# B projected in one pass with the step size, copied and turned by transposes, in an AdaLN, state-space and mixture-of-experts kernel

**Profile.** The page is one execution under the profiler, slowest core; times in us unless marked ns, Lnnn a source line. Parts: engine busy times, 40 slices in busy tenths (PEclk is TensorE's granted clock), DMA queues, the critical chain, the costliest instruction groups (busy, mean ns, idle before and its releaser), DMA issues.

```text
span 468.8 us, 9434 instructions
## 1 busy us (share of the span) xinstructions
PE 455.6 (97%) x2157; PEld 359.1 (77%) x2157; DVE 385.1 (82%) x1137; ACT 376.1 (80%) x747; POOL 361.5 (77%) x293
## 2 busy tenths in 40 slices
PE   7968999999999999999999999999999999999996
PEld 6766777778777778777877778777877778878884
DVE  5887878899898898999889998899899976955452
ACT  3645589879997789879997889878997889889884
POOL 2184396797877887787977897788977898979995
PEclk9996899999999999999999999999999999999999
DMA  7950096629663687539763677439763796469840
GB/s 173 244 169 14 15 240 183 159 84 244 184 182 107 164 207 192 144 95 240 184 185 90 184 192 194 146 105 237 184 174 91 200 245 167 132 164 245 223 123 22
DMA packets 45402, 76.50 MB, mean 163 GB/s; under 512 B 14513, under 2 KB 29121, under 8 KB 45377
## 3 DMA queue, kind: packets, MB, share of 16 engines
q1 hardware_dynamic: 40384, 74.77, 61.8%
q10 hardware_dynamic: 4992, 1.45, 1.5%
HBM read 73.05 MB, written 3.15 MB: 163 GB/s over the span
## 4 chain that ended last, share of the span: by engine, by line
PE 87%; DVE 5%; DMA 3%; ACT 2%; issue 1%; POOL 1%; SPq 1%; POOLq 0%; DVEq 0%; ACTq 0%
PE down_ps L1398 13%; PE down_ps L1401 12%; PE up_ps L1384 12%; PE down_ps L1399 12%; PE up_ps L1385 12%; PE up_ps L1388 12%; PE T_ps L1284 2%; PE Q_ps L1339 2%; DMA cw_b<-cw_d 1%; PE Q_ps L1314 1%; PE T_ps L1297 1%; PE Q_ps L1324 1%; DMA x_sb<-in_L_attn_x 1%; PE Q_ps L1284 1%; PE Q_ps L1305 1%
## 5 line engine op out<-in xcount | busy, mean ns | idle before, releaser
L414 POOL TENSOR_TENSOR g_lo<-g_ring,g_hi 128x512 fp32r<-128x512 f32 x256 | 328.6, 1308 | 70.9 <-ACT g_hi L529 68.1
L941 DVE TENSOR_TENSOR g_ring<-up_ps,cw_b 128x512 f32<-128x512 f32 x256 | 168.8, 683 | 48.0 <-ACT up_ps L517 26.0
L529 ACT CAST g_hi<-g_ring 128x512 fp32r<-128x512 f32 x256 | 156.9, 613 | 19.4 <-PE down_ps L1401 11.9
L517 ACT ACTIVATE up_ps<-up_ps 128x512 f32<-128x512 f32 x256 | 149.9, 586 | 3.9 <-PE up_ps L1388 1.9
L1398 PE MATMUL down_ps<-g_hi,down_lo 128*128 128x512 f32 x256 | 106.4, 416 | 0.0
L1401 PE MATMUL down_ps<-g_lo,down_hi 128*128 128x512 f32 x256 | 101.5, 397 | 0.4 <-POOL g_lo L414 0.3
L1399 PE MATMUL down_ps<-g_hi,down_hi 128*128 128x512 f32 x256 | 101.0, 395 | 0.0
L1384 PE MATMUL up_ps<-h_hi,up_lo 128*128 128x512 f32 x249 | 99.5, 400 | 0.1
L1385 PE MATMUL up_ps<-h_hi,up_hi 128*128 128x512 f32 x249 | 98.9, 397 | 0.0
L1388 PE MATMUL up_ps<-h_lo,up_hi 128*128 128x512 f32 x249 | 98.9, 397 | 0.0
L1398 PEld LDWEIGHTS down_ps<-g_hi,down_lo 128*128 128x128 f32 x256 | 48.2, 188 | 14.4 <-issue 4.7
(11 more groups left out here) (270 smaller groups left out, 519.4 us busy)
## 6 DMA issues: line engine op xcount, KB each, us to landing
cw_b<-cw_d SPq DMA_DIRECT2D x252, 256.0 KB, 4.3
stage<-in_L_ffn_W_down SPq DMA_DIRECT2D x4, 512.0 KB, 3.7
x_sb<-in_L_attn_x SPq DMA_DIRECT2D x7, 256.0 KB, 4.9
out<-out_sb SPq DMA_DIRECT2D x7, 256.0 KB, 4.1
stage<-in_L_ffn_W_up ACTq DMA_DIRECT2D x4, 256.0 KB, 5.4
stage<-in_L_ffn_W_up SPq DMA_DIRECT2D x4, 256.0 KB, 5.1
cw_d<-cw_T SPq DMA_DIRECT2D x16, 64.0 KB, 2.1
wmod_sb<-in_L_wmod SPq DMA_DIRECT2D x1, 384.0 KB, 3.9
```

The source lines that it names most:

```text
L414: nc.gpsimd.tensor_tensor(g_lo[:, half_slot(ch)], g_ring[:, place_of(ch)], g_hi[:, half_slot(ch)].bitcast(fp32), ALU.subtract).then_inc(lo ...
L517: nc.scalar.activation(up_ps[slot(ch)][:], up_ps[slot(ch)][:], ACT.Silu).then_inc(s_done, 1)
L529: nc.scalar.copy(g_hi[:, half_slot(ch)], g_ring[:, place_of(ch)]).then_inc(hi_done, 1)
L941: nc.vector.tensor_tensor(g_ring[:, place_of(ch)], up_ps[slot(ch)][:], cw_b[:, q % SLOTS, place * GT:(place + 1) * GT], ALU.mult).then_inc ...
```

**Starting point.**

- median time of 3 runs: 469.54 us
- the profiled execution: time, span: 470.64 us, 468.8 us
- busy: PE, VectorE, ScalarE, GpSimd: 97%, 82%, 80%, 77%
- chain that ended last, by engine: PE 87%, DVE 5%, DMA 3%, ACT 2%
- idle of PE before L1384, L1385, L1388, L1398, L1399: 0.1, 0.0, 0.0, 0.0, 0.0 us in all
- granted TensorE clock, mean: 0.984
- a chunk in the loop with nothing between (L1401 at 226.90, next at 228.30): 1.40 us, six matmul starts
- ScalarE's copy of 128x256 out of PSUM (L495): 0.38 us

**Computes.**

```python
h = layernorm(x) * (1 + ca) + sa                  # modulation from silu(c) @ wmod
# state-space part, x being h
B_t   = einsum('bld,nd->bln', x, WB) + bB
Delta = softplus(einsum('bld,nd->bln', x, Wd) + bd)     # one step size per token
dA = exp(A * Delta);  dB = (dA - 1) / (A + EPS) * B_t
conv = cumprod(dA);   Ct = shift(conv)
z = dB / (Ct + EPS);  s = cumsum(z);  Y = (Ct * Ct * s) @ Wo.T + bo
x = x + ga * Y
h = layernorm(x) * (1 + cb) + sb
# experts
w   = sigmoid(top 8 of h @ centroids.T), normalised
out = silu(h @ Ws_up) @ Ws_down + sum over experts of w * (silu(h @ W_up) @ W_down)
x = x + gb * out
```

**Patch.** In the loop, B is computed in the same matmuls as the step size: Wd stands as column 65 beside WB_T, and the four matmuls with h1T as the stationary operand now give B and the step-size argument with the tokens on the partitions. ScalarE reads the step size from every 65th column as before and then copies B to SBUF (B_tok); two transposes turn it, where project_B stood. The turned tile needs the pairs of token tiles (0 and 2, 1 and 3) side by side, so the step sizes and B are kept in that order (step_place). spread turns the step sizes by two transposes of 128x128 in place of four matmuls with the identity, in the loop and ahead of it. norm2 waits for the copy of B instead of the step size, as both read T_ps. Groups 0 and 1 keep project_step and project_B.

```diff
--- before.py
+++ after.py
@@ -88,10 +88,10 @@
         dsh_lo = sb("dsh_lo", [P, P], r32)
 
         WB_sb = sb("WB_sb", [N, D])
-        Wd_sb = sb("Wd_sb", [D, 1])
         Wo_sb = sb("Wo_sb", [P, 2, N])
         cent_sb = sb("cent_sb", [E, D])
-        WB_T = sb("WB_T", [D, N])
+        WBd_T = sb("WBd_T", [D, N + 1])
+        WB_T, Wd_sb = WBd_T[:, 0:N], WBd_T[:, N:N + 1]
         Wo_T = sb("Wo_T", [P, D])
         cent_T = sb("cent_T", [D, E])
         bB_sb = sb("bB_sb", [P, 1])
@@ -121,6 +121,7 @@
         xn1 = sb("xn1", [P, TL, D])
         xn2 = sb("xn2", [P, TL, D])
         h1T = sb("h1T", [D, GT])
+        B_tok = sb("B_tok", [P, TL, N])
         sp = sb("sp", [P, 5, TL])
         delta_b = sb("delta_b", [P, TL, N])
         n_sb = sb("n_sb", [P, S])
@@ -204,6 +205,7 @@
         up_done, s_done, g_done, gsh_done, hi_done, lo_done, down_done = (sem(n) for n in (
             "up_done", "s_done", "g_done", "gsh_done", "hi_done", "lo_done", "down_done"))
         shared_lo_done = sem("shared_lo_done")
+        tok_done = sem("tok_done")
         first_ps, first_done, rate_read = sem("first_ps"), sem("first_done"), sem("rate_read")
 
         def need(eng, s, value):
@@ -222,6 +224,10 @@
         def ring_down(g, ch):
 
             return chunks(g, ch - GRING) if ch > GRING else chunks(g - 1, NR + ch - GRING)
+
+        def step_place(t):
+
+            return t % (TL // 2) * 2 + t // (TL // 2)
 
         def slot(ch):
             return (ch - 1) % RING
@@ -279,7 +285,7 @@
                 sync.dma_start(wk[h * N:(h + 1) * N, 0:1], A_log.rearrange("(n o) -> n o", o=1)).then_inc(A_in, 16)
             sync.dma_start(x_sb[:, 1], x_v[1]).then_inc(x_in[1], 16)
             sync.dma_start(WB_sb[:], WB).then_inc(WB_in, 16)
-            sync.dma_start(Wd_sb[:], Wd.rearrange("o d -> d o")).then_inc(Wd_in, 16)
+            sync.dma_start(Wd_sb, Wd.rearrange("o d -> d o")).then_inc(Wd_in, 16)
             sync.dma_start(bd_sb[:], bd.rearrange("(o n) -> o n", o=1).broadcast_to([P, 1])).then_inc(bd_in, 16)
             for h in range(2):
                 sync.dma_start(bB_sb[h * N:(h + 1) * N, :], bB.rearrange("(n o) -> n o", o=1)).then_inc(bB_in, 16)
@@ -449,15 +455,23 @@
                 need(act, b_ps, g)
                 modulate(h1T, (bank, bank), CA, SA, g, h1_done)
 
-            def step_size(g, bank=T_ps):
+            def step_size(g, bank=T_ps, z=None):
 
                 act.wait_ge(d_ps, g + 1)
+                z = bank[:, 0:TL] if z is None else z
                 size = sp[:, 1] if bank is T_ps else bank[:, TL:2 * TL]
-                nc.scalar.activation(size, bank[:, 0:TL], ACT.Abs, bias=bd_sb[:, 0:1]).then_inc(z_done, 1)
-                nc.scalar.activation(sp[:, 0], bank[:, 0:TL], ACT.Relu, bias=bd_sb[:, 0:1])
+                nc.scalar.activation(size, z, ACT.Abs, bias=bd_sb[:, 0:1]).then_inc(z_done, 1)
+                nc.scalar.activation(sp[:, 0], z, ACT.Relu, bias=bd_sb[:, 0:1])
                 act.wait_ge(z_done, g + 1)
                 nc.scalar.activation(sp[:, 2], size, ACT.Silu, scale=-1.0,
                                      bias=minus_one[:, 0:1]).then_inc(sps_done, 1)
+
+            def step_size_and_B(g):
+
+                both = T_ps[:, 0:TL * (N + 1)].rearrange("p (t k) -> p t k", k=N + 1)
+                step_size(g, z=both[:, :, N])
+                act.wait_ge(b_ps, g)
+                nc.scalar.copy(B_tok[:], both[:, :, 0:N]).then_inc(tok_done, 1)
 
             def rates(g, bank=Q_ps):
 
@@ -645,7 +659,7 @@
                     if not last and j == ahead["norm1"]:
                         norm1(g + 2)
                     if not last and j == ahead["step_size"]:
-                        step_size(g + 2)
+                        step_size_and_B(g + 2)
                     if not last and j == ahead["rates"]:
                         rates(g + 2)
                     if j == ACT_FINISH:
@@ -1143,7 +1157,7 @@
             moments1_a(1)
             moments1_b(1)
             dve.wait_ge(wT_ps, 1)
-            nc.vector.tensor_copy(WB_T[:], up_ps[0][:, 0:N]).then_inc(wT_done, 1)
+            nc.vector.tensor_copy(WB_T, up_ps[0][:, 0:N]).then_inc(wT_done, 1)
             dve.wait_ge(xn1_done, TL)
             deviations1_a(1)
             deviations1_b(1)
@@ -1294,25 +1308,44 @@
                 for t in range(TL):
                     if bank is not T_ps:
                         tile_wait(h1_done, 2, g, t)
-                    last = nc.tensor.matmul(bank[:, t:t + 1], h1T[:, t * P:(t + 1) * P], Wd_sb[:], start=True, stop=True)
+                    place = step_place(t)
+                    last = nc.tensor.matmul(bank[:, place:place + 1], h1T[:, t * P:(t + 1) * P], Wd_sb,
+                                            start=True, stop=True)
                 last.then_inc(d_ps, 1)
+
+            def project(g):
+
+                pe.wait_ge(h1_done, 2 * g + 2)
+                for t in range(TL):
+                    place = step_place(t)
+                    last = nc.tensor.matmul(T_ps[:, place * (N + 1):(place + 1) * (N + 1)], h1T[:, t * P:(t + 1) * P],
+                                            WBd_T[:], start=True, stop=True)
+                last.then_inc(d_ps, 1)
+
+            def turn_B(g):
+
+                pe.wait_ge(tok_done, g - 1)
+                pe.wait_ge(aff_read, g)
+                for u in range(TL // 2):
+                    last = nc.tensor.transpose(Q_ps[:, u * P:(u + 1) * P],
+                                               B_tok[:, 2 * u:2 * u + 2].rearrange("p h n -> p (h n)"), ident[:])
+                last.then_inc(b_ps, 1)
 
             def project_B(g, bank=Q_ps):
 
                 if bank is Q_ps:
                     need(pe, aff_read, g)
                 for half in range(2):
-                    last = nc.tensor.matmul(bank[half * N:(half + 1) * N, 0:S], WB_T[:],
+                    last = nc.tensor.matmul(bank[half * N:(half + 1) * N, 0:S], WB_T,
                                             h1T[:, half * S:(half + 1) * S], start=True, stop=True)
                 last.then_inc(b_ps, 1)
 
             def spread(g, bank=Q_ps):
 
                 pe.wait_ge(delta_done, g + 1)
-                for t in range(TL):
-                    half, col = t // (TL // 2), S + t % (TL // 2) * P
-                    last = nc.tensor.matmul(bank[half * N:(half + 1) * N, col:col + P], delta_b[:, t], ident[:],
-                                            start=True, stop=True)
+                for u in range(TL // 2):
+                    last = nc.tensor.transpose(bank[:, S + u * P:S + (u + 1) * P],
+                                               delta_b[:, 2 * u:2 * u + 2].rearrange("p h n -> p (h n)"), ident[:])
                 last.then_inc(delta_ps, 1)
 
             def state_out(g):
@@ -1330,7 +1363,7 @@
 
             def norm2(g, states=True):
                 if states:
-                    pe.wait_ge(sps_done, g + 2)
+                    pe.wait_ge(tok_done, g)
                 transpose_tiles(T_ps, lambda t: xn2[:, t], xn2_done, TL, g).then_inc(xn2_ps, 1)
 
             def affinities(g):
@@ -1502,9 +1535,9 @@
                     if not last and j == ahead["norm1"]:
                         norm1(g + 2)
                     if not last and j == ahead["project_step"]:
-                        project_step(g + 2)
+                        project(g + 2)
                     if not last and j == ahead["project_B"]:
-                        project_B(g + 2)
+                        turn_B(g + 2)
                     if not last and j == ahead["spread"]:
                         spread(g + 2)
                     if j == PE_FINISH:
```

**Forecast.** The prediction took TensorE to bound the kernel. Per group 0.55 + 0.57 - 0.05 = 1.07 us, six groups 6.4 us, plus 0.1 us ahead of the loop: 469.54 - 6.5 = 463.0 us, range 461.2 to 465.8.

**After the run.** New time over old: 0.984, so faster.

The changed kernel takes 462.39 us (median of 4 runs, 460.89 to 462.76) against 469.41 us for the kernel before beside it: 7.0 us less, ratio 0.984 with a 95% interval of 0.9807 to 0.9873. The profiled execution took 460.89 us.

What follows compares the result with a forecast made beforehand.

Steps and rivals of the forecast that it cites:

- TensorE's full queue: In the loop: TensorE, busy 97% of the span, meets almost no wait; what leaves its queue leaves the time, if feeders keep up.
- Two transposes save 0.55 us a group for B and 0.57 us for spread: TensorE, per group: two transposes at 0.23 us replace project_B at 0.78 us and spread's eight passes at 0.80 us.
- 65 columns in place of 1 in the step-size matmuls, +0.05 us: TensorE's step-size matmuls, per group: the wider output adds 0.05 us, from affinities' 1.00 us against 0.95 us.
- ScalarE's copy of B is absorbed: ScalarE, per group: the 0.38 us copy out of PSUM delays g_hi and the silus but should not delay TensorE.
- The feared outcome: ScalarE's delay passes through VectorE's weighing to up's buffers; TensorE stalls about 1.6 us a group: 472.5 us; slower given 0.04.
- norm2, which needs the bank that the copy reads, comes some 2 us after the copy: At norm2's wait in the loop: tok_done was said to come some 2 us before norm2 wants T_ps.
- The two spreads ahead of the loop shorten waits mostly, 0.1 us: Ahead of the loop: the two spreads get shorter, mostly in waits, and were given 0.1 us.
- The sum was 6.4 us for the loop: Groups 2 to 7 in the loop: six times 1.07 us a group, 6.4 us saved.

**Why the prediction was right.**

The kernel was said to take 463.0 us, 6.5 us less, and took 462.39 us, 7.0 us less (ratio 0.984, interval 0.9807 to 0.9873).

**The main cause** is time taken out of TensorE's full queue: a group's projection, turning of B and spread (the turning of the step sizes) cost 2.47 us of it before and 1.36 us after, and the period of a group in the loop fell from 52.1 to 51.0 us. Six groups of 1.1 us are 6.6 us. The stretch of the loop that has none of these pieces took 49.2 us in both kernels. With the step sizes turned by transposes alone the kernel took 464.32 us (468.69 us before the change, beside it; period 51.5 us); with the new B alone it took 465.84 us (period 51.5 us). The parts, 4.4 and 2.9 us, add up to the whole within the measurement.

- **Two transposes save 0.55 us a group for B and 0.57 us for spread.** Both right, and to the hundredth: each place, from the last full matmul ahead to the second behind, takes 0.69 us after, against 1.24 and 1.26 us. The costs came from starts of the full matmuls around a piece, and that of two transposes from route, the piece that turns the routing weights by two transposes of the same size. The busy times would have misled: 0.65 us for B's matmuls and 0.38 us for two transposes make a gain of 0.27 us, half of the true one, as the last matmul's record runs on under the next.
- **65 columns in place of 1 in the step-size matmuls, +0.05 us.** Right in kind, and less: 1.36 against 1.35 us between the full matmuls. Here, unlike in the other terms, the prediction took the lengths of records (1.00 us for affinities, the like with 64 columns, against 0.95 us) and not starts; by starts affinities takes 1.37 us (239.14 to 240.51 us before). The eight loads of h1T a group stay in either kernel, at 0.19 us each.
- **ScalarE's copy of B is absorbed.** Right. The copy was said to delay ScalarE's other tiles by its 0.38 us, with VectorE's tiles ready at least 1 us and GpSimd's over 2 us before TensorE needs them. With the copy made twice in each group, 0.25 us more of ScalarE in a packed stretch, the kernel took 461.50 us and the period stayed 51.0 us. The lead of one GpSimd tile on its matmul, the one right behind the turning of B, fell from 3.1 us to 2.5 us and with two copies to 2.3 us, so it is drawn on and not used up. The feared outcome, ScalarE's delay passed on through VectorE to TensorE (472.5 us), did not occur, nor did the doubled dose bring it about.
- **norm2, which needs the bank that the copy reads, comes some 2 us after the copy.** Right: the copy of the shown group ends at 228.58 us, and norm2's transposes start at 231.29 us.
- **The two spreads ahead of the loop shorten waits mostly, 0.1 us.** The reason failed, and no run measures so small an effect on the time, so this term being harmless is luck. The first of the two spreads stands on the way to group 1's step size: 0.49 us pass from its start to the next matmul's in place of 1.05 us, and the first output of the state-space part starts 0.72 us earlier (30.81 against 31.53 us with the old spreads put back there). That lead is mostly lost afterwards: VectorE waits for the expert weights that the DMA queue brings, TensorE pays back 0.37 us in one wait for VectorE, and at most 0.2 us are left at 95.5 us. With the old spreads put back ahead of the loop only, the kernel took 461.38 us (ratio 0.985 against 0.984). Ahead of that run the lead was expected to reach the end, which the traces don't show: the last routes stand 0.1 us apart.

The sum was 6.4 us for the loop, and the loop gave 6.6 us. The rest of the 7.0 us is within the measurement (the interval of the ratio is 3 us wide), and no run shows that any of it comes from ahead of the loop.

A page of the Trainium skill, Perfetto Trace Analysis, section Transposes, says to use a transpose for a logical transpose rather than a standard matmul. The runs agree and give the price here: with the same paired tiles multiplied by the identity, in fp32, the two operations of one place cost 0.45 us in place of 0.23 us and the kernel took 464.42 us, beside 469.36 us of the kernel before. But this is the smaller half of the gain in spread; two tiles of 64 columns side by side in one stationary operand gave 0.35 us (0.80 to 0.45 us).

**What to carry to other kernels.**

Where one engine's queue is full, price a piece of work by the starts of the regular instructions around it, not by its own busy time, and look in the same trace for an instruction that already does what the change will do. Multiplying by the identity in fp32 only to turn a tile is worth replacing, and tiles of half the width are worth pairing first, if the order of the tiles can be chosen upstream for nothing, as step_place does. A lead won ahead of a loop counts only if it outlives the first transfer that the loop waits for.

**What the runs showed of the hardware that was not expected.**

The weight load of a matmul with a half-width stationary operand (128x64) was not brought forward under the full matmul ahead of it. Three rows of weight loads follow. The first two are from the kernel before: those of B's projection and that of the first full matmul behind it. The third is from the kernel after: those of B's transposes. ("issue" stands for a wait for nothing that the profile shows.)

```profile
243.17 0.20 PEld L1305 LDWEIGHTS Q_ps<-h1T,WB_T 128*64 128x64 f32 x4 [0.37 <-issue]
243.75 0.19 PEld L1398 LDWEIGHTS down_ps<-g_hi,down_lo 128*128 128x128 f32 x1 [0.38 <-issue]
```

```profile
236.57 0.37 PEld L1330 LDWEIGHTS Q_ps<-ident,B_tok 128*128 128x128 f32 x2
```

The half-width load starts 0.01 us ahead of its matmul (243.18 us; a wait of this kind stands before B in each of the six turns, 2.2 us in all), and so does the load of the full matmul behind the piece (243.76 us). The full-width load of the transposes starts together with the full matmul ahead (236.57 us), 0.24 us before its own. So the half-width pieces (B and spread before) start 0.33 us after the full matmul ahead of them, and the paired matmuls and the transposes 0.23 to 0.24 us after it: about 0.1 us of each old place was this entry. It goes with the width and not with the transpose, as fp32 matmuls of paired tiles start after 0.23 us too (239.49 to 239.72 us). The output of the state-space part, with a stationary operand of 64 partitions, also starts 0.33 us after the full matmul (62.49 to 62.82 us in the kernel after).

- Two instructions stand for an fp32 matmul and one for a transpose. B's matmuls, 512 moving columns in all, cost 0.78 us of the queue, the entry of 0.1 us with them, 3.4 times the 0.23 us of a full fp32r matmul with 512. The paired matmuls, 256 columns in all and without that entry, cost 0.45 us, 3.9 times as much a column. The Trainium skill, FP8 and Floating Point Precision, section TensorE Precision Notes, tells of four passes for true fp32; the ratios here are somewhat lower, and no run separates the passes.
- A transpose's record lasts 0.27 us, but two of them cost only 0.23 us of the queue. The Trainium skill, TensorE: Matmul & The Clock Gate, Part 4, gives about 275 ns for one of a 128x128 bf16 tile in a kernel; the record, of an fp32 tile, agrees with it, and the cost in a full stream is less than half of that.
- Ahead of the loop the same instructions ran at two speeds, and the granted clock does not tell them apart. B's four instructions ahead of the loop, from their start to the next matmul's, took 1.05 us in the trace before (20.03 to 21.08 us) and 0.58 us in the run with the step sizes alone (18.39 to 18.97 us), with a granted clock of 1.00 in both from 10 to 20 us. In the changed kernel they took 1.05 us as well, at 0.50. So starts early in the program can be compared between two traces only where the pieces around them last alike.
